# New instruction lists for a transformer layer's last tiles and its feed-forward, with h made by two engines and q rotated before its norm

### What is the reference?

```python
def _layer(x, wqkv, qs, ksc, wo, lg, lb, w1, b1, w2, b2):
    h = shift_token(x)                 # half of the channels come from the token before
    q, k, v = jnp.split(h @ wqkv, 3, axis=-1)          # 8 heads of 64 each
    q = l2norm(q) * qs
    k = l2norm(k) * ksc
    q, k = rotary_xpos(q, k)           # q*cos*scale + rotate_half(q)*sin*scale, k with 1/scale
    o = local_attention(q, k, v)       # softmax over the own and the previous window of 128
    x = x + o @ wo
    h = shift_token(x)
    h = (h - mu) / jnp.sqrt(var + 1e-05) * lg + lb     # layer norm
    a, g = jnp.split(h @ w1 + b1, 2, axis=-1)
    h = a * jax.nn.gelu(g, approximate=False)
    return x + h @ w2 + b2
```

### What does the change do?

In the regular iterations DVE takes its first masks ahead of the split of x, `project(n, 2)` runs its products with the high part of x before it waits for the low part, and `turn_p(att, 2)` goes ahead of `values(att, 0)`. q is rotated straight from PSUM in three DVE operations, and its norm `rn` (now two buffers) is applied as the scale of the mask operation; only k is still scaled first. k of a layer's last tile is turned in another PSUM bank. The normed rows of chunk one lie in the gelu's buffer `gl`, those of chunk two in `sq`. h's high part is made by ACT, its full part by DVE from PSUM (before: both by ACT), and its low part in two halves. From iteration 8 of each layer on, all four engines follow written-out lists. In the stage before, `TABLES_AT` goes from 2 to 5.

```diff
-    ATTENTION_AT, TABLES_AT, ROWS_AT, SPLIT_FROM = 1, 2, 3, 1
+    ATTENTION_AT, TABLES_AT, ROWS_AT, SPLIT_FROM = 1, 5, 3, 1
...
-        hn = sq[:].rearrange("p (t c) -> p t c", c=D)
+        hn = [gl[:].rearrange("p b c -> p (b c)").rearrange("p (t c) -> p t c", c=D),
+              sq[:].rearrange("p (t c) -> p t c", c=D)]
...
-            at = 0 if chunk % NC == 0 else 4
-            return bank[:, at], bank[:, at + 1]
+            return (bank[:, 0], bank[:, 2]) if chunk % NC == 0 else (bank[:, 4], bank[:, 5])
+        def key_bank(n):
+            return bank[:, 1] if n % NW == NW - 1 else pV
...
                 def project(n, j):
                     if j == 2:
-                        pe.wait_ge(s["xT_ready"].sem, s["xT_ready"].upto(n))
+                        if n % NW == 0:
+                            pe.wait_ge(s["xT_ready"].sem, s["xT_ready"].upto(n))
+                        pe.wait_ge(s["x_high"].sem, s["x_high"].upto(n))
...
-                    products = [(k, x, y) for k in range(KT) for x, y in SPLIT_PRODUCTS]
+                    products = [(k, x, y) for x, y in ((0, 0), (0, 1), (1, 0)) for k in range(KT)]
                     for i, (k, x, y) in enumerate(products):
+                        if j == 2 and (x, k) == (1, 0):
+                            pe.wait_ge(s["xT_ready"].sem, s["xT_ready"].upto(n))
...
                 def turn_h(n):
-                        pe.wait_ge(s["scaled"].sem, s["scaled"].upto(n // NC * NW + NW - 1))
+                        pe.wait_ge(s["rotated"].sem, s["rotated"].upto(n // NC * NW + NW - 1, 3))
+                        pe.wait_ge(s["v_ready"].sem, s["v_ready"].upto(n // NC * NW + NW - 1))
...
-                def up(n, j):
+                def up(n, j, half):
+                    to, done, freed = ((pair(n)[0], "lifted", "mixed"), (pair(n)[1], "gated", "gelu"))[half]
                     if j == 0:
-                        pe.wait_ge(f["h_split"].sem, f["h_split"].upto(n))
+                        pe.wait_ge(f["hT_ready"].sem, f["hT_ready"].upto(n))
+                        pe.wait_ge(f["h_full"].sem, f["h_full"].upto(n))
...
+                    products = [(k, x, y) for x, y in ((0, 0), (1, 0), (0, 1)) for k in range(KT)]
+                    for i, (k, x, y) in enumerate(products):
+                        if j == 0 and (y, k) == (1, 0):
+                            pe.wait_ge(f["h_split"].sem, f["h_split"].upto(n))
...
     # TensorE, a layer's last tiles (five, six, seven are tiles 5 to 7)
-                    iteration(layer, NW, first=(lambda: turn_h(one),))
-                    up(one, 0)
-                    iteration(layer, NW + 1, between=ups(one, (1, 2)))
-                    iteration(layer, NW + 2, first=ups(one, (3,)))
...
+                    scores(six, 0)
+                    values(five, 1)
+                    turn_h(one)
+                    scores(six, 1)
+                    project_out(five)
+                    turn_p(six, 0)
+                    turn_p(six, 1)
+                    up(one, 0, 1)
+                    values(six, 0)
+                    up(one, 0, 0)
...
+                    down(one, 3)
+                    turn_h(two)
+                    down(one, 4)
+                    down(one, 5)
...
     # ACT
-                def normalize(n, g=0):
+                def normalize(n, g=0, tiles=None):
                     act.wait_ge(f["offset"].sem, f["offset"].upto(group(n, g)))
-                    if n % NC == 0:
+                    if n % NC > 0:
                         act.wait_ge(s["chain"].sem, s["chain"].upto(n // NC * NW + NW - 1, 2))
-                    if n >= 1:
-                        act.wait_ge(f["turned"].sem, f["turned"].upto(n - 1))
+                    if n >= NC:
+                        act.wait_ge(f["turned"].sem, f["turned"].upto(n - NC))
+                    if n >= NC and n % NC == 0:
+                        act.wait_ge(f["mixed"].sem, f["mixed"].upto(n - 1))
...
-                    for k, from_ in enumerate(pair(n)):
-                        for to in (hF[:, k, :], hT[:, 0, k, :]):
-                            nc.scalar.activation(to, from_, ACT.Identity, bias=lb[:, k:k + 1],
-                                                 scale=lg[:, k:k + 1]).then_inc(f["hT_ready"].sem, 1)
+                    nc.scalar.activation(hT[:, 0, k, :], pair(n)[k], ACT.Identity, bias=lb[:, k:k + 1],
+                                         scale=lg[:, k:k + 1]).then_inc(f["hT_ready"].sem, 1)
...
     # DVE
-                            in1=mask[:, lo:], scale=1.0, scalar=MASKED, op0=ALU.add, op1=ALU.min,
+                            in1=mask[:, lo:], scale=rn[:, n % 2, h:h + 1], scalar=MASKED, op0=ALU.add, op1=ALU.min,
...
+                def rotate_q(n):
+                    c, w = s["rotated"], n % NW
+                    q = pQK[:, 0, :].rearrange("p (h c) -> p h c", c=DH)
+                    for at in range(2):
+                        own, other = turned(at)
+                        nc.vector.tensor_tensor(qb[:, 0, :, own], q[:, :, other],
+                                                trig[:, w, 2, own].unsqueeze(1).to_broadcast([P, HEADS, DH // 2]),
+                                                ALU.mult).then_inc(c.sem, 1)
+                    nc.vector.tensor_tensor(qa[:, 0], q, trig[:, w, 0, :].unsqueeze(1).to_broadcast([P, HEADS, DH]),
+                                            ALU.mult).then_inc(c.sem, 1)
...
+                def h_full(n, k):
+                    dve.wait_ge(f["turned"].sem, f["turned"].upto(n))
+                    nc.vector.tensor_scalar(hF[:, k, :], pair(n)[k], lg[:, k:k + 1], lb[:, k:k + 1], ALU.mult,
+                                            ALU.add).then_inc(f["h_full"].sem, 1)
...
                 def iteration(layer, i):
+                    if att is not None:
+                        masks(att, 0)
                     if new is not None:
                         split_x(new)
                     if att is not None:
-                        masks(att, 0)
                         masks(att, 1)
...
     # DVE, chunk one's last blocks and chunk two's norms, in the first layer
+                        mix(one, 5)
+                        norms_of(two, 1)
+                        h_full(two, 1)
+                        h_full(two, 0)
+                        split_h(two, 1)
+                        split_h(two, 0)
+                        finish(one)
```

More of the change, by code:

```diff
@@ L1497, in up @@
                         pe.wait_ge(lw.ff_low[n // NC], lw.PIECES)
[L1498 to L1508, removed]
@@ L1531, in iteration @@
-                def iteration(layer, i, first=(), between=()):
+                    else:
+                        pe.wait_ge(f[freed].sem, f[freed].upto(n, j))
+                    part = half if j < HB - 1 else 0
+                    products = [(k, x, y) for x, y in ((0, 0), (1, 0), (0, 1)) for k in range(KT)]
+                    for i, (k, x, y) in enumerate(products):
+                        if j == 0 and (y, k) == (1, 0):
+                            pe.wait_ge(f["h_split"].sem, f["h_split"].upto(n))
+                        last = nc.tensor.matmul(to, w1[:, x, k, part, j * P:(j + 1) * P], hT[:, y, k, :],
+                                                start=(i == 0), stop=(i == len(products) - 1))
@@ new lines, in up, with down @@
+                    last.then_inc(f[done].sem, 1)
+                def down(n, j):
+                    if j == 0:
+                        if n % NC == 0:
+                            pe.wait_ge(s["o_ready"].sem, s["o_ready"].upto(n // NC * NW + NW - 1))
+                            pe.wait_ge(s["pT_ready"].sem, s["pT_ready"].upto(n // NC * NW + NW - 1))
+                        else:
+                            pe.wait_ge(f["summed"].sem, f["summed"].upto(n - 1))
+                    pe.wait_ge(f["u_split"].sem, f["u_split"].upto(n, j + 1))
+                    products = SPLIT_PRODUCTS if j < HB - 1 else STACKED_PRODUCTS
+                    for t in range(CT):
+                        for i, (x, y) in enumerate(products):
+                            last = nc.tensor.matmul(pF[:, t, :], u(x, j)[:, t * P:(t + 1) * P], w2[:, y, j, :],
+                                                    start=(j == 0 and i == 0 and t % 2 == 0),
+                                                    stop=(j == HB - 1 and i == len(products) - 1 and t % 2 == 1))
+                        if n == LAST_CHUNK and j == HB - 1 and t == CT // 2 - 1:
+                            last.then_inc(half_done, 1)
+                    if j == HB - 1:
+                        last.then_inc(f["y_done"].sem, 1)
@@ L1556, in iteration @@
                     if att is not None:
+                        turn_p(att, 2)
                         values(att, 0)
-                        turn_p(att, 2)
-                    for step in between:
-                        step()
                     if mid is not None:
@@ L1574, in _ @@
                     one, two = layer * NC, layer * NC + 1
```

(230 more changed lines are left out.)

279 lines of the change are left out of this document (158 added, 121 removed).

### What did one profiled run look like?

How to read it: one execution, slowest core, us unless ns; L and a number is a source line. 1 busy time by engine, 2 the same in 40 slices (tenths; PEclk the granted TensorE clock), 3 DMA queues, 4 the chain that set the end, 5 groups by cost and what they waited for, 6 DMA issues and landing times.

```text
span 692.3 us, 11183 instructions; the slowest of 8 cores (681.1 to 692.3 us)
## 1 busy us (share of the span) xinstructions
PE 566.0 (82%) x3918; PEld 361.2 (52%) x3918; DVE 450.4 (65%) x1059; ACT 386.0 (56%) x856; POOL 259.4 (37%) x350
## 2 busy tenths in 40 slices
PE   1766899989999996579997777778989999667797
PEld 1531233333333333357675665566867767545587
DVE  4426989988999517387888744423578889634332
ACT  1230078877888872147775655633366676663432
POOL 4005402440000000136775423654456677615335
PEclk9985589998999999799998868989999999998999
DMA  7067873570000051000003020000040000100000
GB/s 196 13 193 217 117 98 123 78 169 2 2 2 3 11 147 61 9 0 5 5 5 127 5 73 5 3 2 1 1 133 5 6 6 7 66 2 4 5 30 32
DMA packets 33948, 34.05 MB, mean 49 GB/s; under 512 B 13386, under 2 KB 27747, under 8 KB 33892
## 3 DMA queue, kind: packets, MB, share of 16 engines
q1 hardware_dynamic: 33042, 32.29, 18.8%
q10 hardware_dynamic: 850, 1.05, 0.7%
HBM read 24.81 MB, written 7.34 MB: 46 GB/s over the span
## 4 chain that ended last, share of the span: by engine, by line
PE 26%; DVE 10%; ACT 7%; issue 6%; POOL 5%; DMA 4%; DVEq 0%; ACTq 0%; POOLq 0%; SPq 0%
PE la_bank L1506 6%; PE la_bank L1410 6%; PE la_bank L1524 4%; DMA la_hs<-x_rows 4%; PE la_bank L1456 2%; PE la_bank L1467 2%; POOL la_rt L1819 2%; PE la_bank L1479 2%; ACT la_sq L1671 1%; DVE la_qa L1973 1%; ACT la_pr L1642 1%; PE la_bank L1442 1%; DVE la_sm L1925 1%; POOL la_pn L1808 1%; PE la_bank L1490 1%
## 5 line engine op out<-in xcount | busy, mean ns | idle before, releaser
L950 DVE TENSOR_REDUCE fa_mx<-fa_pR 128x2 f32<-128x1024 f32 x128 | 154.6, 1224 | 20.2 <-PE fa_pR L782 18.7
L932 ACT ACTIVATE fa_P<-fa_pS 128x512 f32<-128x512 f32 x256 | 139.3, 597 | 41.5 <-PE fa_pS L812 34.6
L1808 POOL TENSOR_TENSOR la_pn<-la_pr,la_ri 128x512 f32<-128x512 f32 (+1 forms) x64 | 81.4, 1277 | 84.6 <-DVE la_ri L1934 80.3
L1410 PE MATMUL la_bank<-lw_wqkv,la_xT 128*128 128x512 f32 x288 | 81.4, 423 | 16.5 <-DVE la_xT L1963 13.2
L829 PE MATMUL fa_pO<-fa_P,fa_V 128*32 128x256 f32 x1024 | 83.7, 400 | 2.5 <-ACT fa_OT L914 1.9
L1642 ACT ACTIVATE la_pr<-la_sm,la_mn 128x256 f32<-128x256 f32 (+1 forms) x128 | 62.2, 488 | 36.5 <-DVE la_mn L1925 19.1
L1506 PE MATMUL la_bank<-la_hT,lw_w 128*128 128x512 f32 x264 | 71.3, 425 | 13.7 <-DVE la_hT L2020 6.5
L1410 PEld LDWEIGHTS la_bank<-lw_wqkv,la_xT 128*128 128x128 f32 x288 | 53.5, 198 | 31.3 <-DVE la_xT L1963 16.1
L1506 PEld LDWEIGHTS la_bank<-la_hT,lw_w 128*128 128x128 f32 x264 | 52.3, 204 | 28.0 <-DVE la_uF L2012 7.2
L1456 PE MATMUL la_bank<-ident,la_pn 128*128 128x128 f32 x240 | 40.6, 291 | 16.3 <-POOL la_pn L1808 9.9
L1652 ACT COPY la_pT<-la_bank 128x512 f32<-128x512 f32 (+1 forms) x64 | 35.8, 559 | 30.6 <-PE la_bank L1456 30.6
(11 more groups left out here) (202 smaller groups left out, 1033.1 us busy)
## 6 DMA issues: line engine op xcount, KB each, us to landing
parts_d<-pj_parts SPq DMA_DIRECT2D x8, 512.0 KB, 5.3
lw_stage<-in_L_ffn_wqkv SPq DMA_DIRECT2D x2, 1536.0 KB, 8.0
lw_stage<-in_L_ffn_w SPq DMA_DIRECT2D x4, 640.0 KB
lw_trig<-in_trig SPq DMA_DIRECT2D x2, 1024.0 KB, 8.2
fa_K<-parts_d SPq DMA_DIRECT2D x12, 128.0 KB, 4.5
fa_Q<-parts_d SPq DMA_DIRECT2D x12, 128.0 KB, 7.3
lw_stage<-in_L_ffn_w SPq DMA_DIRECT2D x2, 682.0 KB
pj_x<-in_L_attn_x SPq DMA_DIRECT2D x2, 512.0 KB, 10.0
```

What stands on the lines that cost most here:

```text
L932: nc.scalar.activation(Pr[:, t % 2, h, :], pS[:, i % T, :], ACT.Exp).then_inc(exped.sem, 1)
L950: nc.vector.tensor_reduce(mx[:, half, :, a, q, kh], row_slot(("row", j)), AX.X, ALU.max).then_inc(row_free, 1)
L1410: last = nc.tensor.matmul(to, x_part(n, x, k), wqkv[:, y, k, j * INNER:(j + 1) * INNER], start=(i == 0), stop=(i == len(products) - 1))
L1808: nc.gpsimd.tensor_tensor(pn[:, hp % 2, :, lo:], pr[:, hp % 2, :, lo:], inv, ALU.mult).then_inc(s["weighted"].sem, 1)
```

### What were the times without the change?

| | us |
|---|---|
| time, median of 3 runs (693.18 to 702.61) | 695.46 |
| profiled execution: its time | 694.12 |
| its span, slowest core (cores: 681.1 to 692.3) | 692.3 |
| PE busy | 566.0 (82%) |
| DVE busy | 450.4 (65%) |
| ACT busy | 386.0 (56%) |
| POOL busy | 259.4 (37%) |

### Faster or slower?

New time over old: 0.9376, so faster.

The changed kernel takes 655.54 us (median of 4 runs, 648.05 to 658.82), the kernel before 694.32 us in the same series. The ratio is 0.9376 with an interval of 0.9282 to 0.9469. By the medians the change gains about 39 us. In some executions a pair of cores or more shows a granted clock of 0.81 through whole regular stretches, so the times given are medians of all executions, the ratios leave out executions clearly longer than the kernel's shortest, and stretches are compared by the median of the eight cores or on cores without that clock (called undisturbed).

What follows compares the result with a forecast made beforehand. TensorE was taken to set the pace, with gaps, so gain must come from waits and clock. Terms 11 + 4 + 8 + 7 = 30 us, from 695.5 to 665 us, range 647 to 684 us.

Steps and rivals of the forecast that it cites:

- The sign and the place: Last tiles and feed-forward of both layers; faster by over 2% at 0.74, within 2% 0.19, slower 0.07.
- 11 us from turning the normed rows: Tails: of TensorE's 16.7 us waiting for normalize (10.2) and scaled q and k (6.5), 11 us go.
- 4 us from h: Up-projection: of its 6.5 us wait for h's low part, 4 us go; high products first, ACT and DVE share h.
- 8 us from the regular tiles: Regular tiles: TensorE's waits for x's low part and weighted probabilities, 9.9 us each, lose 8 of 19.8 us.
- the half of a 1207 ns operation per tile: Regular tiles: DVE no longer scales q, saving this much per tile; not counted again in the sum.
- 7 us from the clock: Tails: half of the estimated 14 us that gaps cost TensorE's busy time through a lower granted clock comes back.

### Why was the prediction right on the time, and where it was wrong?

The forecast was 665 us with a range of 647 to 684; measured were 655.5 us. The sign and the place were right: TensorE set the pace in the layers and its waits could be cut without removing a matmul. The sum of 30 us had one term that failed and left out two. That the time came into the range is in part luck: the term that failed was some 8 us too high, and what was left out, some 10 us of other waits and 4 us ahead of the layers, more than made up for it.

**The main cause is the order of the lists in the two tails.** With all changed operations and buffers kept and the old weaving of the tails put back, the tails took 97.5 us and, on the four cores that kept a clock of 1.00 in the regular tiles ahead of it, 114.3 us, against 94.7 and 115.0 before the change and 81.4 and 101.4 after it. (The kernel took 698.94 us, near the 700.04 us of the kernel before, but that total was set by the other four cores, which ran layer two at a granted clock of 0.81; the first four took 669.9 to 677.5 us.) So about 27 of the 39 us hang on the lists, and the changed operations carry nothing there in the old order. What the lists would bring without these operations was not run, and of the 27 us only one step, the later turning of the second chunk's rows, was measured by itself: 6 to 11 us.

**The step that failed: 11 us from turning the normed rows, put down to a separate buffer and to a wait for rotated q only.** The waits of TensorE ahead of that turning fell by 3.4 us, from 16.7 to 13.3. The second chunk's did fall, from 10.2 to 1.9 us, but not by the buffer: with both chunks' rows in one buffer again the kernel took 650.46 us, no more than with two, and the wait stayed at 1 us; with the two buffers kept and the old weaving put back, it was 4.9 us in each layer. It fell because TensorE's turning stands three blocks of the down-projection later; put back behind the first block, it waited 5.0 and 5.2 us again. The profile named ScalarE's normalize as what ended the wait, and the prediction took the cause to be its buffer. The trace of the kernel before speaks against that already: on core 2, in the first layer, the first chunk's rows were turned at 394.9 us and the wait for the second's ended at 452.1 us. What came last was VectorE's norm of the last tile, from 446.9 to 449.9 us, and ScalarE's normalize of that tile at 451.2 us. The rest of the new order brings the rows some 10 us earlier in the first tail: TensorE turned them 81 to 86 us into it before, and 71 to 72 us on the three shortest cores after. The later turning itself makes them no earlier: put back, it still got them at 71 to 72 us on five of the six cores without the lower clock. It gives TensorE other work before it asks for them. The first chunk's wait grew from 6.5 to 11.4 us, because q's rotation stands in VectorE's list behind the split of tile 5's output, which waits for a ScalarE copy behind the normalize itself; with those two steps swapped the wait went from 5.7 to 3.2 us in each layer.

**4 us from h: the wait was sized right (6.5 to 2.0 us), but it is no gain by itself.** In the old weaving the same operations removed the wait and brought one of 4.3 us for the last rotated q and k in its place. The lists had to make room for VectorE's new work.

**8 us from the regular tiles: about right in size.** 5 us were gained in the ten regular tiles and 2 us in the first two. Of the 5 us the new order holds 2: with the old order of the regular iterations five tiles took 68.7 and 68.1 us, against 67.1 and 67.6 with the new one. The rest stayed with the changed operations, among them q's rotation from PSUM, which the prediction counted within its 8 us.

VectorE's saving there is smaller than the half of a 1207 ns operation per tile that the prediction named, since q's norm is now applied in the mask operation. All 128 mask operations (busy us, mean ns), first before, then after:

```profile
L1925 DVE CUSTOM_DVE_ANT_0 la_sm<-la_bank,lw_mask 128x256 f32<-128x256 f32 (+1 forms) x128 | 44.6, 402 | 2.9 <-issue 2.7
```

```profile
L2072 DVE CUSTOM_DVE_ANT_0 la_sm<-la_bank,lw_mask,la_rn 128x256 f32<-128x256 f32 (+1 forms) x128 | 53.2, 463 | 30.2 <-issue 30.2
```

Eight masks a tile at 61 ns more are 0.49 us, against 0.60 us for the half operation. VectorE also makes h's full part now, and its total did not fall (450.4 us before, 451.1 after).

**7 us from the clock: somewhat low.** The medians of TensorE's busy time in the tails, for the same matmuls, fell by 3.7 and 5.1 us, so about 9 us. With the second chunk's turning put back to its old place, its wait of 5 us took 2.9 us of clock with it.

**Left out: the other waits of the tails, and the tables.** Several smaller waits of the tails (for the gated products, the copied weights, the weighted probabilities, x) went too: idle time fell by about 18 us in all, where the terms for turning and h came to 15. And the later load of the rotation tables, which the diff shows in one number, moved the start of the layers. With the load put back alone, the kernel took 660.93 us, and three of its cores waited 4.3 to 6.0 us for the row maxima's transfers and began the layers 7 to 9 us later than the latest core of the changed kernel.

### What carries over to other kernels?

A wait that names an engine tells who came last, not why it mattered: ask first what the waiting engine could do before it asks, and only then how the other could deliver earlier. A new operation that shortens one engine's work pays only where the in-order lists of all engines make room for it, so judge the operation and its place together. And where the slowest core is the metric, look at every core's start: a transfer that disturbs three cores of eight sets the time.

### What did the runs show of the hardware?

Small VectorE operations can take ten times their length. In the profile after, core 4's norm of the second chunk has these steps, beside GpSimd's split of weights:

```profile
415.21 0.16 DVE L86 SCALAR_TENSOR_TENSOR la_rstd<-la_tmp,la_rstd 128x3 f32<-128x3 f32 x1
415.41 1.65 DVE L83 SCALAR_TENSOR_TENSOR la_tmp<-la_rstd 128x3 f32<-128x3 f32 x1
417.10 1.72 DVE L85 TENSOR_TENSOR la_tmp<-la_tmp,la_ve 128x3 f32<-128x3 f32 x1
418.86 1.19 DVE L86 SCALAR_TENSOR_TENSOR la_rstd<-la_tmp,la_rstd 128x3 f32<-128x3 f32 x1
420.07 0.16 DVE L83 SCALAR_TENSOR_TENSOR la_tmp<-la_rstd 128x3 f32<-128x3 f32 x1
```

```profile
415.23 3.57 POOL L1146 TENSOR_TENSOR lw_wqkv<-lw_stage,lw_wqkv 128x768 fp32r<-128x768 f32 x2 [8.16 <-ACT lw_wqkv L1141]
418.76 1.25 POOL L1981 TENSOR_TENSOR la_u<-la_uF,la_u 128x512 fp32r<-128x512 f32 x1
```

Three steps of 0.16 us take 1.65, 1.72 and 1.19 us, each until a GpSimd operation ends. This put 4 us on that core's chain, and is part of why its first tail took 88.4 us where three other cores took 78; just ahead of the norm VectorE had also waited 3.7 us for the DMA of the shifted rows. In the kernel before, all eight cores have such steps of 1.7 us in that norm, and in the changed kernel only cores 1 and 4; what that is worth of the 27 us was not measured. The Trainium skill, page "SBUF — State Buffer", section "Who interferes with whom", says that VectorE and GpSimd share a pair of ports under an exclusive lock; the trace agrees, with up to 1.72 us for a step of 0.16 us that ends with GpSimd's operation.
